# Attention scratch rows in another order: fewer DMAs per unit, no zero rows, another order of the start

**Trace summary.** How to read it: one execution, slowest core, us unless ns; L and a number is a source line. 1 busy time by engine, 2 the same in 40 slices (tenths; PEclk the granted TensorE clock), 3 DMA queues, 4 the chain that set the end, 5 groups by cost and what they waited for, 6 DMA issues and landing times.

```text
span 623.9 us, 12254 instructions
## 1 busy us (share of the span) xinstructions
PE 544.2 (87%) x3353; PEld 255.5 (41%) x3354; DVE 455.1 (73%) x1069; ACT 398.0 (64%) x662; POOL 262.7 (42%) x534
## 2 busy tenths in 40 slices
PE   3458999959999999999999999999999943999960
PEld 1212223323434344343434334433333233999950
DVE  8568887938788878878887887888786143777750
ACT  2302677737877786777678677767667812788850
POOL 6300322223555436455633644522240433277774
PEclk9855999979999999999999999999999965999995
DMA  6313113831131113112211411131110003121200
GB/s 158 81 57 106 45 52 104 252 105 50 46 90 58 46 41 115 53 49 67 80 42 39 116 54 52 53 98 41 43 55 2 0 18 86 37 70 56 63 35 15
DMA packets 32495, 40.96 MB, mean 66 GB/s; under 512 B 6158, under 2 KB 24769, under 8 KB 32460
## 3 DMA queue, kind: packets, MB, share of 16 engines
q1 hardware_dynamic: 29612, 36.05, 19.1%
q0 software_dynamic: 2272, 4.24, 2.0%
q10 hardware_dynamic: 576, 0.27, 0.1%
HBM read 28.64 MB, written 11.51 MB: 64 GB/s over the span
## 4 chain that ended last, share of the span: by engine, by line
PE 69%; DMA 7%; DVE 7%; issue 6%; POOL 5%; SPq 3%; ACT 2%; POOLq 0%; DVEq 0%; ACTq 0%
PE ps L1224 19%; PE ps L1205 19%; PE ps L1212 16%; DVE negm L709 3%; DMA out<-oT,out_number 2%; PE ps L1242 2%; PE ps L1462 2%; PE ps L1301 2%; PE ps L1231 1%; PE ps L1471 1%; POOL out L613 1%; PE ps L1272 1%; DMA ks<-k_parts 1%; DMA k_parts<-parts 1%; POOL frstd L601 1%
## 5 line engine op out<-in xcount | busy, mean ns | idle before, releaser
L709 DVE TENSOR_REDUCE negm<-ps 128x1 f32<-128x512 f32 x480 | 315.0, 688 | 75.8 <-PE ps L1205 74.1
L1026 ACT ACTIVATE probs<-ps 128x1024 f32<-128x1024 f32 x256 | 252.2, 1021 | 116.5 <-PE ps L1212 115.6
L1205 PE MATMUL ps<-ks,qs 96*128 96x512 bf16 x480 | 184.5, 389 | 12.7 <-DMA qs<-mrow 7.1
L1212 PE MATMUL ps<-qs,ks 96*128 96x512 bf16 x512 | 154.3, 385 | 0.2
L1224 PE MATMUL ps<-probs,vs 128*32 128x512 f32 x1024 | 137.3, 608 | 0.2 <-ACT probs L1026 0.2
L1205 PEld LDWEIGHTS ps<-ks,qs 96*128 96x128 bf16 x480 | 46.2, 98 | 169.7 <-DVE negm L709 141.4
L507 POOL CAST negm_p<-negm 128x16 bf16<-128x16 f32 x32 | 6.2, 195 | 148.1 <-DVE negm L709 121.8
L1212 PEld LDWEIGHTS ps<-qs,ks 96*128 96x128 bf16 x512 | 49.7, 99 | 44.9 <-ACT probs L1026 5.0
L1136 ACT ACTIVATE rest<-ps,probs 128x128 f32<-128x128 f32 x156 | 44.9, 381 | 12.5 <-PE ps L1462 12.3
L613 POOL DMA_INDIRECT out<-oT,out_number x36 | 37.2, 1033 | 15.6 <-issue 11.1
L1462 PE MATMUL ps<-rest,probs 128*128 128x128 f32 x312 | 42.8, 282 | 0.3 <-issue 0.3
(11 more groups left out here) (177 smaller groups left out, 610.9 us busy)
## 6 DMA issues: line engine op xcount, KB each, us to landing
qs<-q_parts SPq DMA_DIRECT2D x96, 96.0 KB
ks<-k_parts SPq DMA_DIRECT2D x32, 288.0 KB
q_parts<-parts SPq DMA_DIRECT2D x32, 96.0 KB, 2.3
k_parts<-parts SPq DMA_DIRECT2D x32, 96.0 KB, 2.4
probs<-routed SPq DMA_DIRECT2D x39, 65.0 KB, 1.8
x_sb<-z SPq DMA_DIRECT2D x8, 256.0 KB, 5.4
w_sb<-w SPq DMA_DIRECT2D x1, 2048.0 KB, 9.6
qs<-mrow SPq DMA_DIRECT2D x96, 4.0 KB
```

The source lines that it names most:

```text
L709: V.tensor_reduce(negm[:, par, qb, j:j + 1], ps[:, 4 + qb % 2, :], AX.X, ALU.max, negate=True)\
L1026: A.activation(probs[:, k:k + 2, :], ps[:, 2 * jp:2 * jp + 2, :], ACT.Exp, scale=SCALE)\
L1205: T.matmul(ps[:, 4 + qb % 2, :], qs[:, g, j, P * qb:P * (qb + 1)], ks[:, g, j, :], start=True, stop=True).then_inc(sm["max_ok"], 1)
L1212: last = T.matmul(ps[:, j, :], ks[:, g, j, P * kc:P * (kc + 1)], qs[:, g, j, :], start=True, stop=True)
```

**Old kernel.**

| what | value |
|---|---|
| median time | 625.6 us |
| span of the profiled execution | 623.9 us |
| busy: PE / DVE / ACT / POOL | 544.2 / 455.1 / 398.0 / 262.7 us |
| granted TensorE clock, 33 to 56 us / 116 to 140 us / 140 to 300 us | 0.50 / 0.86 / 1.00 |
| PE busy in 116 to 140 us / 140 to 300 us | 16.85 of 24 / 159.58 of 160 us |
| first store of parts issued / first load of q issued / its k load issued | 19.18 / 21.99 / 24.33 us |
| first matmul of unit 0 / of unit 1 / of the first slot | 32.76 / 45.15 / 55.66 us |
| k load of unit 1 issued | 36.99 us |
| stores of q's and k's parts: count, KB each, median to landing | 32 and 32, 96 KB, 2.3 and 2.4 us |
| loads of q's / of k's parts: count, KB each | 96 of 96 KB / 32 of 288 KB |

**Reference program.**

```python
zn = (z - mu) / jnp.sqrt(var + 1e-05) * ln_w + ln_b
qkv = (zn @ W_qkv + b_qkv).reshape(b, n, 3, H, DH)      # b = 8, n = 512, H = 16, DH = 8
q, k, v = (qkv[:, :, i].transpose(0, 2, 1, 3) for i in range(3))
scores = jnp.einsum('bhqd,bhkd->bhqk', q, k) * scale
attn = jax.nn.softmax(scores, axis=-1)
msa = jnp.einsum('bhqk,bhkd->bhqd', attn, v)
out = msa.transpose(0, 2, 1, 3).reshape(b, n, d) @ W_proj + b_proj
x = _layernorm(z + z + out)                              # then the experts
```

**Modification.** The channels of q and k are ordered (channel in head, group, head in group) instead of (group, channel, head), and the scratch is laid out so that one DMA stores one part of one side for all groups: 6 stores of 128 KB a batch instead of 8 of 96 KB. A unit's q load becomes one DMA of 24 rows, each written three times; its k load becomes three DMAs of 24 rows. The rows of `qs` and `ks` follow that order. The matmuls read 72 rows for the maxima and 75 for the scores, so the zero rows, their DMAs and their memsets go. The ones of `ks` are written once, by VectorE and ScalarE. The row of maxima goes out in one DMA instead of three. At the start the first batch's parts are stored one by one as they are ready, VectorE takes batch 0 from the statistics to zn before it begins batch 1, and the copy of b_v comes after the first batch's parts; ScalarE makes the mid part of k ahead of znT of batch 1.

```diff
-        q_parts = nc.dram_tensor("q_parts", (B, NG, PARTS, GRP * DH, S), BF16).ap()
-        k_parts = nc.dram_tensor("k_parts", (B, NG, PARTS, GRP * DH, S), BF16).ap()
+        q_parts = nc.dram_tensor("q_parts", (B, PARTS, DH, NG, GRP, S), BF16).ap()
+        k_parts = nc.dram_tensor("k_parts", (B, DH, PARTS, NG, GRP, S), BF16).ap()
...
-            def store_parts(b, par, units, signal):
-
-                for g in units:
-                    for side, to in ((0, q_parts), (1, k_parts)):
-                        sp.dma_start(to[bass.ds(b, 1), g].rearrange("o t c n -> c (o t) n"),
-                                     parts[GRP * DH * g:GRP * DH * (g + 1), par, side]).then_inc(signal, 16)
-
-            def zeros(g):
-                sp.dma_start(qs[ROWS:ROWS + PARTS, g, :, :], heads(zero_rows)).then_inc(loaded[g], 16)
-
-            def ones(g):
-                sp.dma_start(ks[ROWS:ROWS + PARTS, g, :, :], heads(one_rows)).then_inc(sm["ones_in"], 16)
+            def store_part(b, par, side, t, signal):
+                if side == 0:
+                    to = q_parts[bass.ds(b, 1), t].rearrange("o d g j n -> (o d g j) n")
+                else:
+                    to = k_parts[bass.ds(b, 1), :, t].rearrange("o d g j n -> (o d) (g j) n")
+                sp.dma_start(to, parts[:, par, side, t]).then_inc(signal, 16)
+
+            def store_parts(b, par, signal):
+                for side in range(2):
+                    for t in range(PARTS):
+                        store_part(b, par, side, t, signal)
+
+            def load_q(b, g):
+
+                src = q_parts[bass.ds(b, 1), :, :, g].rearrange("o t d j n -> (o t d) (j n)")
+                sp.dma_start(qs[0:ROWS, g].rearrange("r j n -> r (j n)"),
+                             src.rearrange("x (o m) -> x o m", o=1).to_broadcast([DH * PARTS, PARTS, GRP * S]))\
+                  .then_inc(loaded[g], 16)
+
+            def load_k(b, g):
+
+                for t in range(PARTS):
+                    sp.dma_start(ks[PARTS * DH * t:PARTS * DH * (t + 1), g].rearrange("r j n -> r (j n)"),
+                                 k_parts[bass.ds(b, 1), :, :, g].rearrange("o d u j n -> (o d u) (j n)"))\
+                      .then_inc(loaded[g], 16)
 
             def load(b, g):
-
-                for t in range(PARTS):
-                    r = slice(t * PARTS * DH, (t + 1) * PARTS * DH)
-                    sp.dma_start(qs[r, g].rearrange("r j n -> r (j n)"),
-                                 q_parts[bass.ds(b, 1), g, t].rearrange("o (d j) n -> o d (j n)", d=DH)
-                                 .to_broadcast([PARTS, DH, GRP * S])).then_inc(loaded[g], 16)
-                sp.dma_start(ks[0:ROWS, g].rearrange("r j n -> r (j n)"),
-                             k_parts[bass.ds(b, 1), g].rearrange("o u (d j) n -> o (u d) (j n)", d=DH)
-                             .to_broadcast([PARTS, PARTS * DH, GRP * S])).then_inc(loaded[g], 16)
+                load_q(b, g)
+                load_k(b, g)
 
             def mrow_out(v, g):
                 sp.wait_ge(sm["mrow_ok"], v + 1)
-                for a in range(PARTS):
-                    sp.dma_start(qs[ROWS + a:ROWS + a + 1, g, :, :], mrow[GRP * a:GRP * (a + 1), :])\
-                      .then_inc(mrow_in[g], 16)
-
-            sp.wait_ge(sm["consts"], 4)
-            ones(0)
-            zeros(0)
-            sp.wait_ge(pr["lo_ok"][0], 2)
-            store_parts(0, 0, (0,), sm["first_out"])
-            store_parts(0, 0, (1, 2), parts_out[0])
-            sp.wait_ge(sm["first_out"], FIRST)
-            load(0, 0)
-            store_parts(0, 0, (3,), parts_out[0])
-            sp.wait_ge(parts_out[0], STORE - FIRST)
-            sp.wait_ge(sm["cleared"], 2)
-            for g in range(1, NG):
-                ones(g)
-                if g < 3:
-                    zeros(g)
-                    load(0, g)
+                sp.dma_start(qs[ROWS:QROWS, g, :, :], mrow[:, :]).then_inc(mrow_in[g], 16)
+
+            for side, t, done in ((0, 0, "hi_ok"), (0, 1, "mid_ok"), (1, 0, "hi_ok"), (0, 2, "lo_ok"),
+                                  (1, 1, "mid_ok"), (1, 2, "lo_ok")):
+                sp.wait_ge(pr[done][0], side + 1)
+                store_part(0, 0, side, t, (sm["first_q"], parts_out[0])[side])
+            sp.wait_ge(sm["first_q"], STORE // 2)
+            load_q(0, 0)
+            sp.wait_ge(parts_out[0], STORE // 2)
+            sp.wait_ge(sm["ones_ok"], NG)
+            load_k(0, 0)
+            load(0, 1)
+            load(0, 2)
             mrow_out(0, 0)
...
-                        zeros((g + 3) % NG)
...
+            pool.memset(vs[:, :, :, :, :], 0.0).then_inc(sm["vs_clear"], 1)
+            pool.wait_ge(sm["vs_clear"], 1)
+            pool.memset(vs[:, :, :, :, DH:DH + 1], 1.0).then_inc(sm["vs_clear"], 1)
             rstd_of(0)
             rstd_of(1)
-
-            pool.wait_ge(sm["rstd_ok"], 2)
-            for t in (qs, ks):
-                pool.memset(t[64:KROWS, 1:NG, :, :].rearrange("p g j n -> p (g j n)").bitcast(U32), 0)\
-                    .then_inc(sm["cleared"], 1)
...
-            z_stats(0)
-            z_stats(1)
+            for g in range(2):
+                V.memset(ks[2 * HW:3 * HW, g, :, :].rearrange("p j n -> p (j n)").bitcast(F32), ONES)\
+                 .then_inc(sm["ones_ok"], 1)
             for b in range(2):
+                z_stats(b)
                 dve.wait_ge(sm["rstd_ok"], b + 1)
                 zn_of(b).then_inc(pr["zn_ok"][b], 1)
-            dve.wait_ge(sm["weights"], WEIGHTS)
-            V.tensor_copy(bv_rep[:, :], bv_col[:, :].to_broadcast([P, P])).then_inc(sm["bv_ok"], 1)
...
+                    dve.wait_ge(sm["weights"], WEIGHTS)
+                    V.tensor_copy(bv_rep[:, :], bv_col[:, :].to_broadcast([P, P])).then_inc(sm["bv_ok"], 1)
...
+            for g in range(2, NG):
+                A.activation(ks[2 * HW:3 * HW, g, :, :].rearrange("p j n -> p (j n)"),
+                             ones_b[2 * HW:3 * HW, 0:1].to_broadcast([HW, GRP * S]), ACT.Copy)\
+                 .then_inc(sm["ones_ok"], 1)
...
             first_mid(0, 0)
+            first_mid(0, 1)
             first_znT(1)
-            first_mid(0, 1)
...
-                T.matmul(ps[:, 4 + qb % 2, :], qs[:, g, j, P * qb:P * (qb + 1)], ks[:, g, j, :],
+                T.matmul(ps[:, 4 + qb % 2, :], qs[0:ROWS, g, j, P * qb:P * (qb + 1)], ks[0:ROWS, g, j, :],
...
-                last = T.matmul(ps[:, j, :], ks[:, g, j, P * kc:P * (kc + 1)], qs[:, g, j, :],
+                last = T.matmul(ps[:, j, :], ks[0:QROWS, g, j, P * kc:P * (kc + 1)], qs[0:QROWS, g, j, :],
```

More of the change, by code:

```diff
@@ L20 @@
 from contextlib import ExitStack
+import struct
 F32 = mybir.dt.float32
@@ L40 @@
 ROWS = PARTS * PARTS * DH
-KROWS = 96
+QROWS = ROWS + PARTS
 HW = 32
@@ L70 @@
 ROUND = 1.5 * 2.0 ** 23
+ONES = struct.unpack("f", struct.pack("HH", 0x3F80, 0x3F80))[0]
 def build(nc, z, ln_w, ln_b, w_qk, w_v, b_qk, b_v, w_proj, b_proj, gate_w, gate_b, w1, b1t, w2, b2, out):
@@ L91, in build @@
         ones_b = sb("ones_b", [P, P], BF16)
-        zero_rows = sb("zero_rows", [PARTS, S], BF16)
-        one_rows = sb("one_rows", [PARTS, S], BF16)
         half = sb("half", [P, QB])
@@ L120, in build @@
         parts = sb("parts", [P, 2, 2, PARTS, S], BF16)
-        qs = sb("qs", [KROWS, NG, GRP, S], BF16)
-        ks = sb("ks", [KROWS, NG, GRP, S], BF16)
+        qs = sb("qs", [QROWS, NG, GRP, S], BF16)
+        ks = sb("ks", [3 * HW, NG, GRP, S], BF16)
         vs = sb("vs", [P, NG, QB, GRP, HW])
@@ L185, in build @@
         MISC = 7
-        names = """consts consts2 cleared qk_weights weights moe_weights ident_ok stat_link stat_ok ve_ok rstd_ok ones_in first_out
+        names = """consts2 qk_weights weights moe_weights ident_ok stat_link stat_ok ve_ok rstd_ok first_q
             bv_ok
-            bias_ok bias_added max_ok max_used nm_link nm_ok mT_ok mrow_ok pair_ok exp_ok vs_ok pv_ok pv_copied
+            bias_ok bias_added max_ok max_used ones_ok nm_link nm_ok mT_ok mrow_ok pair_ok exp_ok vs_clear vs_ok pv_ok pv_copied
             tr_ok rec_ok norm_ok oT_ok oT_copied proj_ok y_ok ystat_ok mom_link yrstd_ok
@@ L210, in build @@
         stored = [sem(f"stored{h}") for h in range(2)]
[L211 to L214, removed]
+        LOAD = 16 * (1 + PARTS)
+        STORE = 16 * 2 * PARTS
+        MROWS = 16
         QK_WEIGHTS, WEIGHTS, MOE_WEIGHTS = 16 * 4, 16 * 6, 16 * 4
@@ L238, in store_pads @@
                 eng.dma_start(routed[bass.ds(at, P), :], pad_row[:, :]).then_inc(sm["pads_out"], 16)
-        def heads(rows_):
-            return rows_[:, :].rearrange("p (o n) -> p o n", o=1).to_broadcast([PARTS, GRP, S])
         def moments(eng, st, mean, var, sem_, before):
@@ L329, in _ @@
+            load(0, 1)
+            load(0, 2)
             mrow_out(0, 0)
             sp.wait_ge(pr["lo_ok"][1], 2)
-            store_parts(1, 1, range(NG), parts_out[1])
+            store_parts(1, 1, parts_out[1])
```

(16 more changed lines are left out.)

**Estimate beforehand.** Where the change acts, the kernel was taken as bound by its start and one TensorE stall: 9.4 us at the start, 6 of the 7.1 us wait and 1 for the clock, total 16.4 less; forecast 609.5 us, range 604 to 616.

**Outcome.** New time over old: 0.971, so faster.

The changed kernel takes 608.8 us (median) beside 626.2 us before on the same chip: the ratio is 0.971, 95% interval 0.9691 to 0.973, 17.4 us less by the medians. The profiled execution has a span of 605.0 us instead of 623.9. Ratios leave out the slow runs (one of the changed kernel's four, at 616.15 us, and one at 638.06 us of the kernel with its loads in the old form); medians keep them.

What follows compares the result with a forecast made beforehand.

Steps and rivals of the forecast that it cites:

- The start: From the first stores to the second unit's maxima: earlier stores and loads save 9.4 us, 6.1 plus the 3.3 hole.
- VectorE's first maxima: At the start: maxima begin when VectorE is free, at about 27.7 us instead of 33.88, 6.1 us less.
- the hole: VectorE's stand of 3.27 us (43.02 to 46.29) before the second unit, waiting for its k load, goes: 3.3 us less.
- the 1 us forecast: At the start: VectorE's side work moves forward by 1 us, so it is free at about 27.7 us.
- The 6 us put for the landing: At the start: loads were taken to land no faster than an estimated 6 us.
- GpSimd's clearing: At the start: 5.45 us of clearing qs and ks goes; under it four zn operations took 5.57 us instead of 1.08.
- TensorE's one wait for the row of maxima: At the stall: 6 of 7.1 us go, as issue ends 3 us earlier and what stands ahead lands sooner.
- The clock: Around the stall, where the granted clock is 0.86: 1 us less.
- from 140 us on: TensorE is busy nearly all the time and waits for none of what is changed: no gain expected.
- The way to end slower: Three k loads queue longer, row 1 us late in each of 28 slots: about 644 us; chance of slower 0.04.

**Why the prediction was right.**

Forecast were 609.5 us, 604 to 616; the time is 608.8 us beside 626.2 before, and 610.9 when measured again beside 626.5. (The parts of the forecast add up to 16.4 us less, which from 625.6 gives 609.2 and not 609.5.)

The main cause is twofold: the loads of q's and k's parts were given another form, in which they run on some 12 DMA engines instead of 3 and the first k load is read 4.3 us after its issue instead of 8.4, and the start was freed so that they are issued about 4 us sooner. With the loads alone in their old form (source broadcast with an outermost dimension of 3; same bytes, same four DMAs a unit) the kernel took 620.7 us; with the old start order alone (clearing, order of VectorE's and ScalarE's work, all stores behind the last part) 618.9 us; with both put back 626.4 us beside 626.5 before, ratio 1.0001. The smaller number of DMAs counts only along with these two: with the zero rows and the three DMAs for the row of maxima put back alone the kernel took 619.8 us, but with both others undone and these still gone it was no faster than before the change. The three single losses, 11.9, 10.1 and 11.0 us, add up to far more than the 17.4 gained; they aren't prices of the parts, and what of them lies in low stretches of the clock is told in the last section.

*The start was put at 9.4 us: 6.1 until VectorE's first maxima, 3.3 for the hole in which it stands between the maxima of the first two units.* Right in sum: 10.2 (first slot at 45.47 instead of 55.66), of which 7.5 until the first maxima (33.88 to 26.42) and 2.6 for the hole (3.27 to 0.65), so that the first was put too low and the second too high. The reading was that VectorE, ready at 28.85, stood until 33.88 for a load, so that only its own work would be left as a bound; after the change it starts at 26.42 with no wait, its own work having moved forward by 2.4 us and not the 1 us forecast. The 6 us put for the landing came from no row, and were on the safe side: from the k load's issue to its first matmul it is 8.4 us before, 4.3 after, 8.1 with the old form put back, and 4.4 with the old order but the new form. It is the form, not the number or the time of issue. With the old form alone the first slot begins 3.1 us later, with the old order alone 5.0, with both 8.1. The hole is 0.65 or 0.66 us in all of these: it went because the second unit's loads no longer wait for stores issued behind the first unit's (k load at 22.35 instead of 36.99). The Trainium skill ("DMA: Bandwidth & Descriptors", section "Why a DMA increments its semaphore by 16 and not by 1") says that a DMA runs on the largest number of engines up to 16 that divides the slowest dimension on both sides. By that rule, an estimate from the loads' dimensions, the old loads would run on 3 engines and the new on 12; the trace agrees: the mean busy share of the 16 engines is 0.19 (3 engines) at 28 to 30 us before the change and 0.76 (12) at 26 to 28 us after it, and mostly 3 and 12 packets are in flight at a time.

*GpSimd's clearing was read as what stretched VectorE's zn.* Right: the four operations of batch 1 take 5.57 us before, 1.12 after, and 7.31 with the old start order, GpSimd's memsets under them again. The Trainium skill ("SBUF — State Buffer", section "SBUF: two separate sides") says that the two engines share a port pair which, for VectorE operations of some modes, one of them holds for its whole instruction while the other fully blocks. By that rule an operation should stand until the memset beside it ends, and the trace agrees: before the change two of the four end at 11.9 and 12.0 us, as the first memset ends (11.8), and the other two at 14.7, as the second does (14.6); the four of batch 0, with no memset beside them, take 0.31 to 0.34 us each.

*TensorE's one wait for the row of maxima (sent by DMA, 7.15 us before) was put at 6 us less, 3 from earlier issue and the rest from sooner landing.* Right: 7.15 to 1.05. The row's issue ended 1.38 us after TensorE's end of work before and 2.01 ahead of it after, 3.4 us; from issue to matmul it is 5.76 and 3.06, 2.7 us. The runs take the two apart: with the loads in the old form the row, issued in time, still lands 6.89 us later (wait 5.63); with the small DMAs put back it lands after 3.00 us, but is issued late (wait 3.77).

*The clock was given 1 us.* This term was too small: it is about 2. ScalarE copies the row of maxima once per slot; between the two copies around this wait the kernel takes 22.85 us before and 14.66 after, 8.2 less, of which the wait is 6.1. Before, the granted clock was 0.50 (1.2 GHz) when the matmuls went on after about 7 us with little work, and back at 1.00 after 135 us; after the change TensorE stands 1 us and the clock stays at 1.00 (2.4 GHz).

*Nothing was expected from 140 us on.* Right for the attention: 18.0 us of lead after the stop, 17.4 at its end. The profiled experts differ by 1.6 us (99.3 and 97.6); a second profile of the changed kernel has 99.5, so that is no part of the gain.

*The way to end slower, three k loads queueing longer than one broadcast so that the row comes late in each slot,* did not come: TensorE's waits for the row after the change are 1.1 us in all, one wait.

**What to carry to other kernels.**

A broadcast load can be written with the repeat outermost, innermost or as separate copies, with the same bytes (the rows come in another order, which both operands of the matmul must share); where a load's lag is twice that of its neighbours, try the other order before looking at its size, and read the share of busy DMA engines while it lands (0.19 and 0.76 here). In an in-order DMA queue, ask of the one small transfer that is waited for two separate things: when its issue ends, and what lands ahead of it. A wait after which the granted clock is low costs more than its length (here 6.1 us of wait, 8.2 us in all). An experiment that undoes one part of a change gives what is lost without it, and not its price: three of them add up to 33 us here, for a gain of 17.4.

**What the runs showed that was not expected.**

The low stretch of the clock at the start of the first slot differs by kernel or execution: the first slot takes from 14.7 to 17.7 us (between ScalarE's copies of the row in the first and in the second slot) for the same work. With what the clock takes after the wait, this is as large as the effect of a single part here: the three kernels with one thing undone end 4 to 8 us above the changed kernel's 608.8 plus what their start and their wait add (2 us less beside the 610.9 of its second measurement). Why the stretch differs is open.

One DMA of 16 KB (the first layer's biases) holds the SyncE queue for 11.5 to 12.1 us of issue in every kernel that was traced, and the loads behind it in that queue come that close to the slot that needs them; no run leaves it out.
